# A quantised feed-forward layer rewritten without engine loops: one pipeline, paired tail tiles, part of the elementwise work on GpSimd

## The edit

The feed-forward is written out as straight code. The two 64-row tails of a pair of chunks share one 128-row tile, so 44 tiles take the place of 48. x is scaled on GpSimd and turned chunk by chunk within the gate and up pipeline, two chunks ahead. Gate and up have three pairs of PSUM banks and four silu buffers. Of every second tile ScalarE also writes the scaled up product to SBUF, and GpSimd makes the product silu x up. In the down stage four PSUM banks and three z buffers are used, the residual is added on GpSimd, the tail is scaled and clipped once per two steps, and statistics come one step later. Merged weight operations work on whole tiles.

```diff
-IN_ROWS = [min(P, INNER - P * it) for it in range(IT)]
+FULL = INNER // P
+TAIL = INNER - FULL * P
+IT = FULL + 1
...
+SLOTS_F = 3
+SILUS = 4
+HALF_TOK = TOK // 2
+OUT_STEPS = B * TT // 2
+DOWN_BANKS = 4
+ZBUF = 3
+def hidden_tiles():
+    tiles = []
+    for cp in range(NCK // 2):
+        for c in (2 * cp, 2 * cp + 1):
+            tiles += [(c, it) for it in range(FULL)]
+        tiles.append((2 * cp, FULL))
+    return tiles
...
+        by_pool = [j % 2 == 1 for j in range(NT)]
...
+        def down_step(m):
+            s2, q = divmod(m, 2)
+            cp, off = divmod(s2, 2)
+            return 2 * cp + q, q, off
...
@@ TensorE @@
+            def gate_up(j):
+                c, it = tiles[j]
+                pe.wait_ge(s_xT, min(c + (2 if it == FULL else 1), NCK))
+                if j >= SLOTS_F:
+                    if by_pool[j - SLOTS_F]:
+                        pe.wait_ge(s_up, own(j - SLOTS_F))
+                    else:
+                        pe.wait_ge(s_hv, own(j - SLOTS_F))
+                for g in range(2):
+                    dst = psum[:, 2 * (j % SLOTS_F) + g, :]
+                    for q in range(2 if it == FULL else 1):
+                        rows_ = slice(TAIL * q, TAIL * (q + 1)) if it == FULL else slice(0, P)
+                        n = rows_.stop - rows_.start
+                        for kt in range(KT):
+                            last = T.matmul(dst[rows_, :], wT[g][:, kt, it * P:it * P + n],
+                                            xT[:, kt, (c + q) * TOK:(c + q + 1) * TOK], start=kt == 0, stop=kt == KT - 1)
+                last.then_inc(s_gu, 1)
...
+            for j, (c, it) in enumerate(tiles):
+                gate_up(j)
+                if it == 2 and c + 2 < NCK:
+                    turn_x(c + 2)
...
@@ ScalarE @@
-            with act.Fori(0, NCK) as c:
-                for it, r in enumerate(IN_ROWS):
-                    act.wait_ge(s_gu, IT * c + it + 1)
-
-                    act.wait_ge(s_h, IT * c + max(it - 1, 0))
-                    A.activation(silu[it % 2][0:r, :], psum[0:r, 2 * (it % 2), :], ACT.Silu,
-                                 scale=winv[0][0:r, it:it + 1]).then_inc(s_silu, 1)
+            def gate(j):
+                it = tiles[j][1]
+                act.wait_ge(s_gu, j + 1)
+                if j >= SILUS:
+                    wait_h(act, j - SILUS)
+                A.activation(silu[j % SILUS][:, :], psum[:, 2 * (j % SLOTS_F), :], ACT.Silu, scale=winv[0][:, it:it + 1])\
+                 .then_inc(s_silu, 1)
+                if by_pool[j]:
+                    n = own(j) - 1
+                    if n >= 2:
+                        act.wait_ge(s_hp, n - 1)
+                    A.activation(up[n % 2][:, :], psum[:, 2 * (j % SLOTS_F) + 1, :], ACT.Identity,
+                                 scale=winv[1][:, it:it + 1]).then_inc(s_up, 1)
...
+            for m in range(OUT_STEPS):
+                if m + 2 < OUT_STEPS:
+                    h_scaled(m + 2)
+                if m >= 2:
+                    normalised(m - 2)
...
@@ VectorE @@
+            for j, (c, it) in enumerate(tiles):
+                if not by_pool[j]:
+                    multiply_up(j)
+                if it == 1 and c + 2 < NCK:
+                    clip_x(c + 2)
+                if j >= 2:
+                    magnitude(j - 2)
...
-                s2.then(V.tensor_tensor(z[par][:, :, :], z[par][:, :, :], y[:, bass.ds(2 * m, 2), :], ALU.add))
...
+            for m in range(OUT_STEPS):
+                scale_down(m)
+                if m + 2 < OUT_STEPS:
+                    clip(m + 2)
+                if m:
+                    statistics(m - 1)
+            statistics(OUT_STEPS - 1)
...
@@ GpSimd @@
+            def scale_x(m):
+                if m >= 2:
+                    pool.wait_ge(s_xq, m - 1)
+                G.tensor_scalar(rounded[m % 2], y[:, m * XT:(m + 1) * XT, :], ainv[:, 0:1], MAGIC, ALU.mult, ALU.add)\
+                 .then_inc(s_xr, 1)
+
+            def multiply_up(j):
+                n = own(j) - 1
+                pool.wait_ge(s_up, n + 1)
+                G.tensor_tensor(h_tile(j), silu[j % SILUS][:, :], up[n % 2][:, :], ALU.mult).then_inc(s_hp, 1)
+
+            def add_residual(m):
+                zt = z[m % ZBUF][:, :, :]
+                pool.wait_ge(s_z, m + 1)
+                G.tensor_tensor(zt, zt, y[:, token_tiles(m), :], ALU.add).then_inc(s_za, 1)
...
+            for j, (c, it) in enumerate(tiles):
+                if it == 0 and c + 2 < NCK:
+                    scale_x(c + 2)
+                if by_pool[j]:
+                    multiply_up(j)
+            for m in range(OUT_STEPS):
+                add_residual(m)
+                if m:
+                    deviations(m - 1)
+            deviations(OUT_STEPS - 1)
```

More of the change, by code:

```diff
@@ L1583, in feed_forward @@
         downT = sb("downT", [P, IT, E], BF16)
+        tiles = hidden_tiles()
+        NT = len(tiles)
+        by_pool = [j % 2 == 1 for j in range(NT)]
         top = sb("top", [P, 2])
-        toprow = sb("toprow", [1, P])
         topone = sb("topone", [1, 1])
@@ L1590, in feed_forward @@
         xT = sb("f_xT", [P, KT, B * S], BF16)
[L1591 to L1594, removed]
+        silu = [sb(f"silu{n}", [P, TOK]) for n in range(SILUS)]
+        up = [sb(f"up{n}", [P, TOK]) for n in range(2)]
+        hmax = sb("hmax", [P, NT])
+        hr = [sb(f"hr{n}", [P, FULL, HALF_TOK]) for n in range(2)]
+        hq = [sb(f"hq{n}", [P, FULL, HALF_TOK], BF16) for n in range(2)]
+        hr_tail = [sb(f"hr_tail{n}", [P, HALF_TOK]) for n in range(2)]
+        hq_tail = [sb(f"hq_tail{n}", [P, HALF_TOK], BF16) for n in range(2)]
         rounded = [hr[n][:, 0:XT, :] for n in range(2)]
@@ L1600, in feed_forward @@
         dtab = sb("dtab", [P, E])
-        z = [sb(f"z{n}", [P, 2, E]) for n in range(2)]
+        z = [sb(f"z{n}", [P, 2, E]) for n in range(ZBUF)]
         stats = sb("f_stats", [P, 2, 6])
@@ L1655, in _ @@
             sp.dma_start(clips[:, :], dram["clips"].partition_broadcast(P)).then_inc(s_load, 16)
-            sp.wait_ge(s_dt, 1)
-            sp.wait_ge(s_wc, 5)
+            sp.wait_ge(s_wc, 4)
             for t in range(KT):
                 sp.dma_start(drow[:, t * P:(t + 1) * P], dscale[t:t + 1, :]).then_inc(s_dr, 16)
[L1661 to L1666, removed]
+            for m in range(OUT_STEPS):
+                sp.wait_ge(s_res, m + 1)
+                sp.dma_start(out[:, token_tiles(m), :], res[m % 2][:, :, :]).then_inc(s_store[m % 2], 16)
             for par in range(2):
-                sp.wait_ge(s_store[par], 16 * (1 + OUT_PAIRS // 2))
+                sp.wait_ge(s_store[par], 16 * (OUT_STEPS // 2))
         @block.tensor
@@ L1681, in everywhere, with turn_x, project_down @@
                  .then_inc(s_all, 1)
+            def turn_x(m):
+                pe.wait_ge(s_xq, m + 1)
+                if m >= 2:
+                    pe.wait_ge(s_xT, m - 1)
+                bank = psum[:, 6 + m % 2, :].bitcast(BF16)
+                for kt in range(KT):
+                    for t in range(XT):
+                        last = T.transpose(bank[:, (XT * kt + t) * P:(XT * kt + t + 1) * P],
+                                           xq[m % 2][:, t, kt * P:(kt + 1) * P], identb[:, :])
+                last.then_inc(s_xt, 1)
+            def gate_up(j):
+                c, it = tiles[j]
+                pe.wait_ge(s_xT, min(c + (2 if it == FULL else 1), NCK))
[9 more added lines that the diff above has]
+                        n = rows_.stop - rows_.start
+                        for kt in range(KT):
+                            last = T.matmul(dst[rows_, :], wT[g][:, kt, it * P:it * P + n],
+                                            xT[:, kt, (c + q) * TOK:(c + q + 1) * TOK], start=kt == 0, stop=kt == KT - 1)
+                last.then_inc(s_gu, 1)
+            def project_down(m):
+                c, q, off = down_step(m)
+                pe.wait_ge(s_hq, m + 1)
+                if m >= DOWN_BANKS:
+                    pe.wait_ge(s_z, m + 1 - DOWN_BANKS)
+                rows_ = slice(TAIL * q, TAIL * (q + 1))
+                for t in range(2):
+                    dst = psum[:, m % DOWN_BANKS, t * E:(t + 1) * E]
+                    tok = slice(t * P, (t + 1) * P)
+                    for it in range(FULL):
+                        T.matmul(dst, hq[m % 2][:, it, tok], downT[:, it, :], start=it == 0, stop=False)
+                    last = T.matmul(dst, hq_tail[m // 2 % 2][rows_, tok], downT[rows_, FULL, :], start=False, stop=True)
+                last.then_inc(s_down, 1)
             everywhere(0)
@@ L1687, in _ @@
                 for kt in range(KT):
-                    for it, r in enumerate(IN_ROWS):
+                    for it in range(IT):
+                        r = P if it < FULL else TAIL
                         bank = psum[:, 2 * n + kt, :].bitcast(BF16)
@@ L1714, in _ @@
-            pe.wait_ge(s_xT, XSTEPS)
```

(145 more changed lines are left out.)

197 lines of the change are left out of this document (71 added, 126 removed).

## The computation

```python
def act_fake_quant(x, clip):                      # one scale for the whole tensor
    scale = sigmoid(clip) * max(abs(x)) / 127
    return clip_(round(x / scale), -128, 127) * scale
def weight_fake_quant(w):                         # one scale per row
    scale = max(abs(w), axis=1) / 127
    return clip_(round(w / scale), -128, 127) * scale
xq   = act_fake_quant(x, clip_x)                              # (4, 1024, 256)
gate = xq @ weight_fake_quant(w_gate).T                       # w_gate: (704, 256)
up   = xq @ weight_fake_quant(w_up).T                         # (4, 1024, 704)
h    = act_fake_quant(silu(gate) * up, clip_down)
x    = layernorm(x + h @ weight_fake_quant(w_down).T)         # w_down: (256, 704)
```

## Baseline

| what | value |
|---|---|
| the profiled execution's own time / span | 2496.42 us / 2494.7 us |
| TensorE, VectorE, ScalarE, GpSimd busy, whole span | 77%, 64%, 38%, 45% |
| mean granted TensorE clock, whole span | 0.926 |
| feed-forward: first load issued | at 2285.5 us |
| first scaling of x (L1767) | at 2315.0 us |
| first gate matmul (L1727) | at 2334.5 us |
| maximum of h reduced (L1913) | at 2417.3 us |
| first scaling of h (L1799) | at 2419.35 us |
| end of the span | 2494.7 us |

### One profiled run, no edit

One profiled execution on the slowest core, in us unless ns is written; L12 is line 12 of the kernel. 1 busy time (PEld: TensorE's weight loads), 2 busy tenths in 40 slices (PEclk: granted clock), 3 DMA queues, 4 the chain that ended last, 5 costly groups with the idle time before them and its releaser, 6 DMA issues. The chain is left out here.

```text
span 2494.7 us, 42000 instructions
## 1 busy us (share of the span) xinstructions
PE 1920.4 (77%) x16813; PEld 1120.9 (45%) x16813; DVE 1595.4 (64%) x2763; ACT 937.7 (38%) x1285; POOL 1116.1 (45%) x891
## 2 busy tenths in 40 slices
PE   6888878888878888888888886387777887872565
PEld 3444444444444444444444433255555655651222
DVE  6665665665656666666666651457878768785577
ACT  0222212222212222222222232185756756770656
POOL 0455445445445545545545463326554463552003
PEclk8999989999989999999999998699999998995785
DMA  6122112112112212212212110100000000001002
GB/s 203 26 52 52 45 47 67 39 41 62 39 50 54 52 37 58 47 37 56 49 37 66 31 38 22 61 2 7 2 7 2 2 2 2 2 2 37 0 0 67
DMA packets 56951, 93.75 MB, mean 38 GB/s; under 512 B 26560, under 2 KB 38720, under 8 KB 52288
## 3 DMA queue, kind: packets, MB, share of 16 engines
q1 hardware_dynamic: 47552, 90.92, 14.5%
q10 hardware_dynamic: 9216, 0.27, 0.2%
HBM read 52.89 MB, written 4.46 MB: 23 GB/s over the span
## 5 line engine op out<-in xcount | busy, mean ns | idle before, releaser
L713 POOL TENSOR_TENSOR acc<-acc,probs 128x1024 f32<-128x1024 f32 (+3 forms) x320 | 548.8, 1715 | 167.6 <-ACT probs L488 139.6
L488 ACT ACTIVATE probs<-psum 128x1024 f32<-128x1024 f32 (+3 forms) x384 | 290.5, 809 | 697.5 <-PE psum L394 697.5
L386 PE MATMUL psum<-operands 64*128 64x512 f32 (+3 forms) x1536 | 312.2, 515 | 70.4 <-DVE maxa L604 29.0
L1126 ACT ACTIVATE onehot<-psum 128x1024 bf16<-128x1024 f32 x320 | 321.7, 1033 | 2.6 <-PE psum L971 2.6
L990 PEld LDWEIGHTS psum<-piece,onehot 128*128 128x128 bf16 x7680 | 269.1, 100 | 108.0 <-ACT vs L1133 38.6
L990 PE MATMUL psum<-piece,onehot 128*128 128x64 bf16 x7680 | 279.9, 197 | 35.3 <-ACT vs L1133 29.0
L604 DVE TENSOR_REDUCE maxa<-psum 128x2 f32<-128x1024 f32 (+3 forms) x256 | 259.0, 1023 | 63.3 <-PE psum L364 58.9
L410 PE MATMUL psum<-probs,vals 128*64 128x512 f32 (+3 forms) x1536 | 293.5, 504 | 4.4 <-POOL probs L694 4.4
L694 POOL TENSOR_SCALAR_AFFINE_SELECT probs<-probs 128x256 f32<-128x256 f32 x256 | 134.1, 535 | 343.3 <-ACT probs L488 343.3
L971 PE MATMUL psum<-i0T,near 128*128 128x512 bf16 x640 | 202.0, 401 | 84.6 <-ACT onehot L1126 77.7
L1514 POOL TENSOR_TENSOR vs<-vs,wgt 128x1280 f32<-128x1280 f32 x64 | 155.0, 2422 | 235.1 <-DVE wgt L1376 235.1
(11 more groups left out here) (202 smaller groups left out, 3144.7 us busy)
## 6 DMA issues: line engine op xcount, KB each, us to landing
operands<-turned SPq DMA_DIRECT2D x124, 256.0 KB, 4.4
rden<-inverse_rows SPq DMA_DIRECT2D x64, 256.0 KB, 3.8
wqk<-in_wqk SPq DMA_DIRECT2D x16, 512.0 KB, 3.1
wv<-in_wv SPq DMA_DIRECT2D x16, 256.0 KB, 2.6
y<-in_x SPq DMA_DIRECT2D x1, 4096.0 KB, 20.1
wo<-in_wo SPq DMA_DIRECT2D x16, 256.0 KB, 2.7
out<-res SPq DMA_DIRECT2D x16, 256.0 KB, 2.1
xT<-in_xT SPq DMA_DIRECT2D x3, 1024.0 KB, 6.7
```

The lines of the kernel that those rows point to most:

```text
L386: nc.tensor.matmul(dst[:, hh, 0:width], ops[n % 2][rows, 1, kt * P:(kt + 1) * P].bitcast(F32), ops[n % 2][rows, 0, a:a + width].bitcast(F3 ...
L488: nc.scalar.activation(probs[u % PBUF][:, :, 0:width], slot("s", n, u)[:, :, 0:width], ACT.Exp, scale=1.0 / D ** 0.5).then_inc(s_exp, 1)
L713: G.tensor_tensor(dst, dst, src, ALU.add).then_inc(s_acc, 1)
L1126: A.activation(onehot[:, n % 2, k, :], bc[m % 2], ACT.Relu).then_inc(s_oh, 1)
```

## Timing with the edit

Faster: a run takes 1.6% less time than it did.

The kernel after takes 2461.13 us (median of 4 runs, 2449.60 to 2463.07) against 2498.26 us for the kernel before: a ratio of 0.9841, 95% interval 0.9818 to 0.9865, so 37 us less. The profiled execution took 2463.07 us and its span is 2461.4 us, against 2496.42 and 2494.7 us.

The account below looks back on a forecast made before the run. The prediction took ScalarE to bound gate and up after the change, and four nearly level engines the down step. 2498.7 - 41 (x stage, gate and up) - 15 (down stage) gave 2443 us, range 2427 to 2462.

Parts of the forecast that it names:

- the 56 us that the sum took off: In the feed-forward: 41 us saved in the x stage with gate and up, and 15 us in the down stage.
- A ring through two PSUM slots: In gate and up before: projection, silu and product through two slots, 1.72 us a tile against VectorE's 0.75 + 0.67 us.
- The x stage sinks into the pipeline, 15 us saved: Before gate and up: the 19.5 us x stage is hidden except for about 4 us before the first projection.
- With fill and waits I take 57 us: Gate and up: 57 us for 82.8, with ScalarE the limit at 51.5 us, VectorE 50 and TensorE about 47.
- GpSimd's products, 0.95 us each, hidden: In gate and up: products at 512/1280 of 2.37 us, 21 us in all on GpSimd, hidden.
- 3.5 us a down step and 4 of fill and drain: Down stage: four engines about level at 2.65 to 2.9 us a step; 60 us for 75.3, 15 us saved.
- The way to a slower kernel: Feed-forward: SBUF contention and half clock give gate and up 95 us, a down step 5 us, about 2505 us; slower 0.02.

## Afterwards

### Why the prediction was right, and which steps of it were wrong

The prediction was 2443 us with a range of 2427 to 2462; the kernel takes 2461 us, at the upper edge. The direction was right. Of the 56 us that the sum took off, the feed-forward gave 39.4 in the trace. Two stages were forecast 9.4 and 9.1 us too short, and only the width of the range took that in, by 1 us: the interval of the ratio reaches to 2464 us, past the range's end. That the time fell inside the range is in part luck.

- **The main cause of the gain is not the pipeline with x in it and not the products on GpSimd.** With both taken back (x turned ahead, all products on VectorE) the feed-forward takes 170.9 us, against 169.8 us with them and 209.2 us before: 38.3 of the 39.4 us come without either. They are a sum of plain parts. Straight code gives 8.8 us (209.2 to 200.4), with seven fewer table loads of 1.28 us on ScalarE. Waits at the chunk joints that ask only for the tile that frees the slot give 5.6 us (to 194.8). A third pair of PSUM banks with four silu buffers gives 3.3 us (174.2 to 170.9). The 20.6 us between 194.8 and 174.2 came as a group and split by stage: shared tails with 44 tiles for 48 and the new tile order (gate and up 71.1 to 64.0), x scaled on GpSimd (weights and x 48.5 to 39.9), and the new down stage (73.2 to 68.6). That the 8.6 us in front come from x and not from the wider weight operations stands in the traces of these two kernels: from the start of the feed-forward to the last operation on the weights' scales they show 26.2 and 26.5 us, from there to the first gate weight load 22.3 and 13.3. ScalarE no longer scales x between its copies (the eight copies start within 8.9 us, 13.7 before), and the first two chunks are scaled while VectorE still quantises weights. What the parts of the other two stages give by themselves was not measured.
- **"A ring through two PSUM slots" as what bound gate and up before, beside VectorE: only in part.** With all of x turned ahead and all products on VectorE, two slots without the drain at the joints and with 44 tiles take 64.0 us, three take 59.4. The drain at the end of each chunk, 6.2 us, was not in the prediction.
- **"The x stage sinks into the pipeline, 15 us saved": right in its stage, and lost again in the next.** Weights and x went from 48.9 to 32.4 us, 16.5 saved. But with all of x ahead of gate and up that stage takes 47.9 us instead of 66.4, for 8.7 us more ahead of it. The interleaving costs more than twice what it hides.
- **"With fill and waits I take 57 us" for gate and up: the step that failed, by 9.4 us.** Busy times of VectorE and ScalarE (50 and 51.5 us) were summed and about right; the order in the queues was not looked at. The turning of x stands behind the third tile of a chunk in TensorE's queue, while its input is ready only when GpSimd has finished an earlier product and scaled x, and VectorE has finished the product of the second tile and clipped x. TensorE idled 12.7 us for that clip and ScalarE 11.3 us for the turned x. With all products on VectorE and the clips short again ScalarE still idled 12.4 us, so the long clips are not the cause. With turning and copy two tiles later, and nothing else changed, the stage takes 55.1 us and the kernel 2447.8 us. The 57 us would have been about right for that order. The sum also took the products moved to GpSimd for a saving, and as built they bring 1.4 us in this stage, no more than the scatter (67.8 us without them): part of the gain in gate and up came by another way than the one forecast.
- **"GpSimd's products, 0.95 us each, hidden": mis-sized.** They take 1.34 us on average, 1.27 at least. The length was scaled from 2.37 us for 1280 elements, as if none of it were fixed; GpSimd's sum also left out its six scalings of x, 1.17 us each. GpSimd did not become the limit (34.6 of 66.4 us busy), but VectorE waits beside them: a clip of x took 1.12 us on average, and 0.68 us with no products on GpSimd.
- **"3.5 us a down step and 4 of fill and drain": wrong by 9.1 us.** The work per engine was about right (forecast 2.65 us for VectorE and 2.9 for the others; in four steps of 3.8 us VectorE had 2.9 us each, TensorE 2.8, GpSimd and ScalarE 2.6), but the step took 3.8 us, and fill and drain 69.1 - 16 x 3.8 = 8.3 us. The step is a ring through two in-order queues: on VectorE the statistics of a finished step stood behind a clip that waits for ScalarE, and on ScalarE the next scaling stood behind a normalising that waits for those statistics. With the statistics ahead of the clip a step takes 3.34 us and the stage 63.9 us. In that kernel GpSimd is busy 31.3 of 34 us, and a two-element operation of it takes 0.67 us instead of 0.23; what remains above 3.0 us is probably VectorE and GpSimd waiting for each other, which no kernel here isolates.
- **The way to a slower kernel (GpSimd and VectorE slow each other, half the clock, gate and up 95 us) came in its first half only.** The two do slow each other, as above. The granted clock was 0.88 while x was interleaved and 1.00 in the last 12 us of the stage.

Open: what shared tails and tile order give apart, what in the down stage gives its 4.6 us, and whether the late turn and the early statistics add up.

### What to carry to other kernels

When work of another stage is woven into a pipeline, sum not only the busy times but follow one item through every in-order queue: place each of its instructions where its input is already done, not where it first fits. Two items as small as the position of one turn (11.3 us) and the order of two calls (5.2 us) were worth more here than moving half the products to an idle engine (1.1 us as built, 11 us once x was out of the pipeline). And test each part of a rewrite against the rest: here two parts that look like the core of the change (x in the pipeline and products on GpSimd) cancel each other, and the plain ones carry it.

### What was not expected of the hardware

- **VectorE and GpSimd exclude each other in some operations.** The clip of x (int16 read with a stride, bf16 written) takes 684 ns with no product on GpSimd and 1.75 us when it starts 0.08 us after one, that is until 0.56 us after the product's end; reductions and products with one PSUM operand (675 and 749 ns) are not lengthened. In the other direction a two-element operation of GpSimd took 672 ns on average instead of 229 when clips stood beside it. The Trainium skill, "SBUF — State Buffer", section "SBUF: two separate sides", says that the two share a pair of ports, which one of them holds for a whole instruction while the other waits; the trace agrees, with the numbers above.
- **The paired tails are nearly free on TensorE.** The two 64-column halves write different halves of the same PSUM banks, and their eight matmuls take 0.99 us from first start to the start of the next tile; a full tile has four and takes 0.87. The timeline of the kernel after:

```profile
2340.59 0.63 PE L1748 MATMUL psum<-f_xT,gateT 128*64 128x512 bf16 x4
...
2341.04 0.60 PE L1748 MATMUL psum<-f_xT,upT 128*64 128x512 bf16 x4
...
2341.58 0.60 PE L1748 MATMUL psum<-f_xT,gateT 128*128 128x512 bf16 x2
...
2342.45 0.59 PE L1748 MATMUL psum<-f_xT,gateT 128*128 128x512 bf16 x2
```

  The Trainium skill, "TensorE: Matmul & The Clock Gate", part 3 on packing small matmuls, says that matmuls in distinct column groups of the array run at the same time; the trace agrees.
- **The unchanged part before the feed-forward is not of fixed length.** In the ten profiles, whose instructions are the same up to there, it ended between 2278.8 and 2296.0 us. A difference of that size, 17 us, between the spans of two profiles says nothing of the change; the times of the changed stages are the ones to compare.
